# Layer means and variances as two fp32r products, with new program head, last norm and masks

**Trace summary.** How to read it: one execution, slowest core, us unless ns; L and a number is a source line. 1 busy time by engine, 2 the same in 40 slices (tenths; PEclk the granted TensorE clock), 3 DMA queues, 4 the chain that set the end, 5 groups by cost and what they waited for, 6 DMA issues and landing times.

```text
span 872.3 us, 10788 instructions
## 1 busy us (share of the span) xinstructions
PE 829.6 (95%) x3732; PEld 576.8 (66%) x3736; DVE 699.8 (80%) x1039; ACT 632.9 (73%) x823; POOL 25.1 (3%) x41
## 2 busy tenths in 40 slices
...
DMA packets 10364, 23.97 MB, mean 27 GB/s; under 512 B 1182, under 2 KB 2120, under 8 KB 9544
## 3 DMA queue, kind: packets, MB, share of 16 engines
...
## 4 chain that ended last, share of the span: by engine, by line
PE 90%; DVE 5%; ACT 3%; issue 1%; DMA 1%; POOL 0%; ACTq 0%; DVEq 0%
PE bank L1255 18%; PE bank L1256 18%; PE bank L1257 18%; PE bank L1279 6%; PE bank L1386 3%; PE bank L1353 3%; PE bank L1283 3%; PE bank L1286 3%; PE bank L1362 3%; PE bank L1373 2%; PE bank L1502 2%; PE bank L1324 1%; PE bank L1435 1%; PE bank L1399 1%; PE bank L1345 1%
## 5 line engine op out<-in xcount | busy, mean ns | idle before, releaser
L806 ACT ACT_TABLE_LOAD x92 | 118.0, 1283 | 1.6
L1255 PE MATMUL bank<-x1l,W1h 128*128 128x512 f32 x256 | 111.3, 435 | 0.2 <-DVE Y L916 0.2
L1255 PE MATMUL bank<-hl,W2h 128*128 128x512 f32 x256 | 109.5, 428 | 0.1
L651 ACT ACTIVATE HF<-bank,allvec 128x512 f32<-128x512 f32 x128 | 83.0, 685 | 34.9 <-PE bank L1257 27.4
L1256 PE MATMUL bank<-hh,W2l 128*128 128x512 f32 x256 | 100.5, 393 | 0.0
L1256 PE MATMUL bank<-x1h,W1l 128*128 128x512 f32 x256 | 100.5, 392 | 0.0
L1257 PE MATMUL bank<-hh,W2h 128*128 128x512 f32 x256 | 100.3, 392 | 0.0
L1257 PE MATMUL bank<-x1h,W1h 128*128 128x512 f32 x256 | 100.3, 392 | 0.0
L1255 PE MATMUL bank<-xl,WAh 128*128 128x512 f32 x192 | 82.6, 430 | 13.5 <-DVE xl L836 11.7
L946 DVE TENSOR_TENSOR hl<-HF,hh 128x1024 fp32r<-128x1024 f32 x64 | 80.4, 1255 | 2.2
L1256 PE MATMUL bank<-xh,WAl 128*128 128x512 f32 x192 | 77.0, 401 | 0.0
...
## 6 DMA issues: line engine op xcount, KB each, us to landing
...
```

Of the source, the lines that this page charges most:

```text
L651: act.activation(HF[:, j % 2, f % 2], slot(f"U{f}", L, t), ACT.Gelu_apprx_tanh, bias=col(L, "b1", f)).then_inc(S["h"], 1)
L806: act.preload_act_table_set(need)
L1255: pe.matmul(out, wh, l, start=start, stop=False)
```

**Starting point.**

| what | value |
|---|---|
| median of 3 runs | 872.68 us (871.9 to 874.23) |
| the profiled execution's own time | 874.05 us |
| its span in the trace | 872.3 us |
| TensorE busy | 829.6 us (95%) |
| VectorE busy | 699.8 us (80%) |
| ScalarE busy | 632.9 us (73%) |
| GpSimd busy | 25.1 us (3%) |
| share of TensorE in the chain that ended last | 90% |
| first matmul starts at | 11.69 us |
| matmul starts from then to 16.94 us, and after it | 0.43 us apart, then 0.23 us apart |
| VectorE's first work (waits for the vectors' load) | 8.67 us |
| last norm: first square at / last multiply ends at | 854.75 / 869.15 us |
| TensorE busy in 830 to 850 us / 850 to 873 us | 14.91 of 20 / 7.69 of 23 us |

**Computes.**

```python
for i in range(4):                                   # 4 layers, x is (2, 1024, 256)
    residual = x
    Q = elu(x @ Wq[i] + bq[i]) + 1.0;  K = elu(x @ Wk[i] + bk[i]) + 1.0
    v = x @ Wv[i] + bv[i]
    KV = einsum('nsh,nsh->nh', K, v);  Ksum = sum(K, axis=1)
    V = Q * KV[:, None, :] / (Q * Ksum[:, None, :] + 1e-06)
    a = gelu(gelu(V @ Wo[i] + bo[i]))
    x = _ln(a + residual, ln1_s[i], ln1_b[i])        # mean and variance over 256 features
    residual = x
    f = gelu(gelu(x @ W1[i] + b1[i]) @ W2[i] + b2[i])
    x = _ln(f + residual, ln2_s[i], ln2_b[i])        # and again
x = _layernorm(x0 + x)
x = _layernorm(x + cross_attention(x, ctx))          # 16 heads, 77 keys
# routed block: the 128 best of 1024 tokens of each sequence, causal attention and a SwiGLU
x = _layernorm(x + routed(x))                        # the last norm
```

**Modification.** The row sum of each layer norm (and, for the variance, the sum of squares) is now split as the other operands are: ScalarE copies it to fp32r (steps rhi, shi), GpSimd subtracts that to make the remainder (rlo, slo), and TensorE adds the product of the remainder and that of the high part. The sum of squares stands in place in the first half of the squares, and both its parts and those of the row sum lie in buffers that held others before.

The program head: the constants made from the bias vectors move from VectorE's first work to a step `pm` behind three subtractions; the loads are reordered over the two DMA queues (the output weights on SyncE's, the first W1 on ScalarE's behind the inputs); ScalarE's list begins with the K weights ahead of the input; and 20 products of the 1/256 matrix with itself stand ahead of TensorE's list. The last norm has buffers of its own for each tile of a sequence, and its sum of squares moves from GpSimd to VectorE. The causal mask goes into PSUM with one bf16 product of 512 columns for each bank instead of four fp32 products of 128. The step lists of all engines and the PSUM banks are laid out anew.

```diff
@@ ScalarE, layers
+            if step in ("rhi1", "rhi2"):
+                after(act, f"rs{k}", u)
+                act.activation(SHI[k][:, :], RS[k][:, :], ACT.Copy).then_inc(S[f"rhi{k}"], 1)
+            if step in ("shi1", "shi2"):
+                after(act, f"ss{k}", u)
+                act.activation(QHI[k][:, :], SQ[k][:, 0], ACT.Copy).then_inc(S[f"shi{k}"], 1)
@@ VectorE, layers
-                after(dve, f"var_mm{k}", u - 1)
-                dve.tensor_tensor(SS[k][:, :], SQ[k][:, 0], SQ[k][:, 1], ALU.add).then_inc(S[f"ss{k}"], 1)
+                dve.tensor_tensor(SQ[k][:, 0], SQ[k][:, 0], SQ[k][:, 1], ALU.add).then_inc(S[f"ss{k}"], 1)
@@ GpSimd, layers
+            if step in ("rlo1", "rlo2"):
+                after(pool, f"rhi{k}", u)
+                pool.tensor_tensor(SLO[k][:, :], RS[k][:, :], SHI[k][:, :].bitcast(F32),
+                                   ALU.subtract).then_inc(S[f"rlo{k}"], 1)
+            if step in ("slo1", "slo2"):
+                after(pool, f"shi{k}", u)
+                pool.tensor_tensor(QLO[k][:, :], SQ[k][:, 0], QHI[k][:, :].bitcast(F32),
+                                   ALU.subtract).then_inc(S[f"slo{k}"], 1)
@@ TensorE, layers
-                after(pe, f"rs{n}", u)
-                pe.matmul(out, ones_inv[:, :], RS[n][:, :], start=True, stop=True).then_inc(S[f"mean_mm{n}"], 1)
+                after(pe, f"rlo{n}", u)
+                pe.matmul(out, ones_inv[:, :].bitcast(F32R), SLO[n][:, :], start=True, stop=False)
+                pe.matmul(out, ones_inv[:, :].bitcast(F32R), SHI[n][:, :], start=False,
+                          stop=True).then_inc(S[f"mean_mm{n}"], 1)
...
-                after(pe, f"ss{n}", u)
-                pe.matmul(out, ones_inv[:, :], SS[n][:, :], start=True, stop=True).then_inc(S[f"var_mm{n}"], 1)
+                after(pe, f"slo{n}", u)
+                pe.matmul(out, ones_inv[:, :].bitcast(F32R), QLO[n][:, :], start=True, stop=False)
+                pe.matmul(out, ones_inv[:, :].bitcast(F32R), QHI[n][:, :], start=False,
+                          stop=True).then_inc(S[f"var_mm{n}"], 1)
@@ TensorE, causal mask and head
-                    for h in range(HB):
-                        pe.matmul(two("f.mask", b, n)[:, g, h * P:(h + 1) * P], ident[:, :], causal[:, :], start=(h == 0),
-                                  stop=False)
+                    pe.matmul(two("f.mask", b, n)[:, g].rearrange("p (h k) -> p h k", k=P), ident16[:, :],
+                              causal16[:, None, :].to_broadcast([P, HB, P]), start=True, stop=False)
...
+        for _ in range(WARM):          # WARM = 20
+            pe.matmul(bank[:, 7, 0:P], ones_inv[:, :], ones_inv[:, :], start=True, stop=True)
@@ last norm: ScalarE, VectorE (GpSimd's own step is gone)
-                if g:
-                    fafter(act, "ss", b, g)
-                act.activation(final[b][0][:, :, :], Rf[b][:, g], ACT.Square).then_inc(FS["sqr"], 1)
+                act.activation(final[b][g][0][:, :, :], Rf[b][:, g], ACT.Square).then_inc(FS["sqr"], 1)
...
-                Z0, Z2 = final[b][2:]
+                Z0, Z2 = final[b][g][1:]
                 fafter(act, "var_mm", b, g + 1)
-                if g:
-                    fafter(act, "out", b, 3 * g)
...
+            if step == "ss":
+                SQf = final[b][g][0]
+                fafter(dve, "sqr", b, g + 1)
+                dve.tensor_tensor(SQf[:, 0], SQf[:, 0], SQf[:, 1], ALU.add).then_inc(FS["ss"], 1)
```

More of the change, by code:

```diff
@@ new lines @@
+    V0:02 O1:00 O0:01 O1:01 K1:03 V1:02 V0:03 Q0:03 mean1:00 V1:03 Q1:03 mean1:01 var1:00 O0:02 O1:02 O0:03
+    O1:03 U0:00 U1:00 var1:01 U2:00 U3:00 mean1:02 D0:00 U4:00 U5:00 U6:00 U7:00 D1:00 var1:02 D2:00 mean1:03
+    D3:00 U0:01 U1:01 U2:01 U3:01 U4:01 U5:01 D0:01 mean2:00 D1:01 U6:01 U7:01 var1:03 D2:01 var2:00 D3:01 U0:02
+    U1:02 U2:02 U3:02 U4:02 U5:02 D0:02 U6:02 mean2:01 D1:02 U7:02 K0:10 K1:10 D2:02 var2:01 U0:03 D3:02 V0:10
+    V1:10 Q0:10 Q1:10 K0:11 K1:11 V0:11 mean2:02 V1:11 U1:03 U2:03 U3:03 U4:03 U5:03 U6:03 D0:03 U7:03 O0:10
@@ new lines @@
+    O1:10 var2:02 D1:03 Q0:11 Q1:11 D2:03 mean1:10 D3:03 K0:12 K1:12 Q0:12 var1:10 Q1:12 V0:12 V1:12 O0:11 O1:11
+    U0:10 U1:10 U2:10 U3:10 mean2:03 U4:10 mean1:11 U5:10 D0:10 U6:10 var2:03 D1:10 U7:10 D2:10 var1:11 D3:10
+    K0:13 K1:13 Q0:13 V0:13 V1:13 Q1:13 U0:11 mean2:10 U1:11 U2:11 U3:11 O0:12 O1:12 U4:11 var2:10 D0:11 U5:11
+    D1:11 U6:11 mean1:12 U7:11 O0:13 O1:13 K0:20 Q0:20 Q1:20 V0:20 var1:12 K1:20 D2:11 V1:20 mean1:13 D3:11
+    U0:12 U1:12 U2:12 U3:12 U4:12 var1:13 mean2:11 U5:12 D0:12 U6:12 U7:12 D1:12 var2:11 D2:12 U0:13 U1:13 D3:12
@@ new lines @@
+    U2:13 U3:13 K0:21 K1:21 U4:13 mean2:12 Q0:21 Q1:21 V0:21 V1:21 D0:13 var2:12 U5:13 U6:13 U7:13 O0:20 O1:20
+    D1:13 O0:21 D2:13 O1:21 mean1:20 D3:13 V0:22 V1:22 K0:22 var1:20 K1:22 mean1:21 Q0:22 Q1:22 mean2:13 U0:20
+    U1:20 U2:20 var2:13 U3:20 U4:20 U5:20 U6:20 D0:20 U7:20 var1:21 D1:20 K0:23 K1:23 V0:23 V1:23 Q0:23 Q1:23
+    D2:20 U0:21 D3:20 U1:21 U2:21 U3:21 O0:22 O1:22 mean2:20 O0:23 U4:21 U5:21 U6:21 D0:21 var2:20 U7:21
+    mean1:22 D1:21 O1:23 D2:21 D3:21 var1:22 mean1:23 K0:30 K1:30 V0:30 Q0:30 mean2:21 Q1:30 V1:30 U0:22 U1:22
@@ new lines @@
+    U2:22 U3:22 var2:21 U4:22 U5:22 U6:22 D0:22 U7:22 D1:22 var1:23 D2:22 K0:31 K1:31 Q0:31 Q1:31 V0:31 V1:31
+    U0:23 U1:23 D3:22 U2:23 U3:23 U4:23 U5:23 O0:30 O1:30 mean2:22 D0:23 U6:23 U7:23 D1:23 mean1:30 var2:22
+    O0:31 O1:31 D2:23 D3:23 var1:30 K0:32 Q0:32 Q1:32 V0:32 V1:32 mean2:23 K1:32 c.kp:00 mean1:31 U0:30 U1:30
+    U2:30 U3:30 U4:30 U5:30 U6:30 D0:30 var2:23 c.bp:00 D1:30 U7:30 D2:30 var1:31 D3:30 K0:33 K1:33 V0:33 V1:33
+    Q0:33 Q1:33 mean2:30 c.kp:01 U0:31 U1:31 U2:31 U3:31 U4:31 U5:31 U6:31 O0:32 O1:32 D0:31 var2:30 D1:31 O0:33
@@ new lines @@
+    O1:33 mean1:32 D2:31 c.vp:00 U7:31 c.vp:01 c.vp:02 c.vp:03 var1:32 c.vp:04 D3:31 c.vp:10 c.vp:11 mean1:33
+    c.vp:12 c.vp:13 c.vp:14 U0:32 U1:32 U2:32 U3:32 var1:33 mean2:31 D0:32 U4:32 D1:32 U5:32 U6:32 U7:32
+    c.mean0:00 var2:31 D2:32 U0:33 D3:32 U1:33 U2:33 U3:33 c.var0:00 U4:33 U5:33 D0:33 U6:33 mean2:32 c.q:00
+    c.mean0:10 c.s:00 U7:33 c.s:01 D1:33 c.var0:10 c.s:02 c.fifth:00 c.t:00 D2:33 c.s:03 var2:32 c.t:01 c.t:02
+    D3:33 c.q:01 c.q:10 c.s:04 c.s:05 c.t:03 c.q:11 c.s:06 c.mean0:20 mean2:33 c.fifth:01 c.t:04 c.den:00 c.s:07
@@ new lines @@
+    c.pv:00 c.s:10 c.t:05 c.t:06 c.t:07 c.s:11 c.var0:20 c.s:12 c.pv:01 c.fifth:10 c.den:01 var2:33 c.t:10
+    c.s:13 c.q:20 c.q:21 c.o:00 c.s:14 c.t:11 c.t:12 c.s:15 c.t:13 c.o:01 c.s:16 c.fifth:11 c.t:14 c.den:10
+    c.t:15 c.s:17 c.s:20 c.pv:10 c.s:21 c.t:16 c.t:17 c.mean0:30 c.var1:00 c.s:22 c.fifth:20 c.t:20 c.den:11
+    c.pv:11 c.t:21 c.var0:30 f.tx:00 f.tx:01 c.t:22 c.s:23 c.o:10 c.o:11 c.t:23 c.s:24 c.s:25 c.q:30 c.s:26
+    c.s:27 c.den:20 c.var1:10 c.fifth:21 c.t:24 c.q:31 c.s:30 c.pv:20 c.s:31 f.sc:00 c.t:25 c.t:26 f.sc:01
@@ new lines @@
+    c.t:27 f.tx:02 c.s:32 f.col:00 c.den:21 c.fifth:30 c.t:30 c.s:33 c.t:31 c.s:34 c.t:32 c.pv:21 c.t:33 c.s:35
+    c.fifth:31 c.t:34 f.tx:03 c.den:30 c.s:36 c.s:37 f.rank:00 f.rank:01 f.rank:02 c.o:20 c.pv:30 f.rank:03
+    c.t:35 c.t:36 c.t:37 f.rank:04 f.rank:05 f.rank:06 c.pv:31 f.rank:07 c.den:31 f.oh:00 c.o:21 f.ga:00 c.o:30
+    f.ms:00 c.var1:20 c.o:31 f.qk:00 f.v:00 f.mask:00 c.var1:30 f.sc:10 f.s:00 f.tx:10 f.mask:01 f.s:01 f.sc:11
+    f.tx:11 f.tx:12 f.col:10 f.tp:00 f.tx:13 f.tp:01 f.rank:10 f.rank:11 f.pv:00 f.pv:01 f.rank:12 f.rank:13
@@ L84 @@
+    f.rank:14 f.rank:15 f.rank:16 f.rank:17 f.ao:00 f.oh:10 f.ms:01 f.ga:10 f.f1:00 f.ms:10 f.f2:00 f.f1:01
+    f.f2:01 f.qk:10 f.v:10 f.mask:10 f.mask:11 f.s:10 f.s:11 f.dn:00 f.tp:10 f.tp:11 f.pv:10 f.pv:11 f.sct:00
+    f.sct:01 f.ao:10 f.sct:02 f.sct:03 f.ms:11 f.var:00 f.f1:10 f.f2:10 f.f1:11 f.var:01 f.f2:11 f.dn:10
+    f.sct:10 f.sct:11 f.sct:12 f.sct:13 f.var:02 f.var:03
     """)
 ACT_ORDER = steps_of("""
[L86 removed]
@@ L112 @@
-    c.dinv:30 c.exp:37 c.fifth:31 c.pt:37 c.dinv:31 f.oh:00 c.sq1:20 f.xs:00 f.rstd:00 c.rstd1:20 c.sq1:30
-    f.q:00 c.rstd1:30 f.srow:10 f.xn:10 f.xn:11 f.exp:00 f.srow:11 f.exp:01 f.pt:00 f.xn:12 f.pt:01 f.xn:13
-    f.x1sq:00 f.rstd:01 f.silu:00 f.silu:01 f.oh:10 f.xs:10 f.rstd:10 f.square:00 f.square:01 f.q:10 f.zguess:00
-    f.zguess:01 f.exp:10 f.exp:11 f.pt:10 f.pt:11 f.x1sq:10 f.rstd:11 f.silu:10 f.silu:11 f.square:02
-    f.square:03 f.zguess:02 f.zguess:03
+    wk:00 xh:00 wq:00 wv:00 xh:01 kexp:00 w1a:00 w1b:00 qexp:00 xh:02 kexp:01 qexp:01 w2:00 xh:03 vexp:00
@@ new lines @@
+    vexp:01 qexp:02 kexp:02 go:00 go:01 rhi1:00 wk:10 kexp:03 rhi1:01 sq1:00 qexp:03 shi1:00 wv:10 wq:10 vexp:02
+    rstd1:00 sq1:01 vexp:03 x1h:00 go:02 shi1:01 h0:00 rhi1:02 rstd1:01 h1:00 sq1:02 h2:00 go:03 shi1:02 h3:00
+    x1h:01 rhi1:03 rstd1:02 sq1:03 gd:00 h0:01 shi1:03 rhi2:00 h1:01 h2:01 sq2:00 shi2:00 h3:01 x1h:02 rstd1:03
+    rstd2:00 gd:01 h0:02 xh:10 h1:02 h2:02 rhi2:01 sq2:01 h3:02 x1h:03 shi2:01 kexp:10 rstd2:01 gd:02 xh:11
```

(94 more changed lines are left out.)

159 lines of the change are left out of this document (38 added, 121 removed).

**Effect.** The kernel now needs 0.6% less time.

The changed kernel takes 867.63 us (median of 4 runs, 867.26 to 867.89) against 872.61 us before (4 runs, 871.9 to 874.23): ratio 0.994, 95% interval 0.9923 to 0.9957. It is 5 us faster, where 30 were forecast. The profiled execution took 867.56 us, its span is 865.8 us.

The account below looks back on a forecast made before the run. TensorE was taken to bound the layers, the latency chain the last 23 us. Gains of 17 (norm products) + 3 (masks) + 3.5 (last norm) + 2.5 (head) + 4 (lists) = 30 us gave 842 us, 8 in 10 between 829 and 858.

Parts of the forecast that it names:

- the price of the split: Layer norms: 64 ScalarE copies (39 us), 64 GpSimd subtractions (about 1.34 us each, engine idle), chains about 4 us longer.
- a longer chain for each norm: Each norm's chain becomes about 4 us longer through copy and subtraction, which the interleaving of tiles must hide.
- the saving on TensorE: Norm means and variances: two fp32r products (0.46 us) replace one fp32 (0.86 us), 0.40 us each for 64, 25 us together.
- the 17 us: Norm products: gain expected after some 8 us of the 25 us TensorE saving come back as waits.
- 8 us of waits: Layers: some 8 us of the 25 us saved were expected to come back as TensorE waits.
- its slower case: Longer norm chains exposed in half of 32 norms, 16 x 4 = 64 us against 32 gained, about 905 us; slower: 0.04.
- 88 to 91% of ScalarE's time in the layers: Layers: 64 copies of 0.61 us, 39 us, would lift ScalarE to about this share of the stretch.
- masks 3: Causal masks: 32 fp32 products become 8 wide ones, at most 5 us, of which about 3 on the path.
- last norm 3.5: Program's end: separate buffers save about 2 us, the sum on VectorE and earlier second square about 1.5 more.
- head 2.5: Program's start: about 1.3 us from VectorE's earlier start, up to 2.4 us from 20 warming products, half counted.
- lists 4: Reordered tail lists may add some us; 4 us stand in the sum.
- the half that was counted: Head: 20 idle products might raise the clock, up to 2.4 us; half counted as they end well before the first load lands.

**Why the prediction was wrong.**

The main cause: GpSimd's 64 subtractions stop VectorE. (GpSimd takes the row sums and sums of squares minus their fp32r copies, the remainders that TensorE multiplies.) With them VectorE's busy time rose from about 704 to 747 us for the same work, and where they are done with no product waiting for them the kernel takes 867.2 us, with them left out 842.9. With fills of the same length that read nothing in their place, and every wait kept, it takes 844.9 us and VectorE is busy for 707.6. Those 20 to 24 us take back what two cheap products in place of a dear one save. TensorE's granted clock explains little of it: its mean was 0.985 in the changed kernel and 0.988 without the subtractions, by estimate at most 3 us.

The step that failed is the price of the split. The prediction counted 64 ScalarE copies, a longer chain for each norm, and GpSimd as "idle", needing 1.34 us for one subtraction. It put the cost to VectorE at nothing, without giving a reason. But work on the idle engine was not free here beside a VectorE that is 88% busy (211.2 of 240 us): a VectorE sum that takes 0.69 us alone took 1.67 us when it began 0.19 us after a subtraction. The kernel before held the sign of it: two of its 64 subtractions hl<-HF,hh took 2.20 and 2.18 us in place of 1.22 (a mean of 1255 ns against a median of 1225), both while GpSimd was adding two chunks for the cross attention. Looking at the slowest of a group, not its mean, would have shown it.

What the prediction said of the products was right. It put the saving on TensorE at 25 us; the kernel with one fp32 product (865.7 us) has TensorE busy for 826.0 us, the one with two fp32r products and no subtractions (842.9 us) for 799.4. That is 26.6 us of work and 22.8 us of time, more than the 17 us that were expected to reach the end. With the chain of each norm kept at its length by the fills it is some 18 us (0.9697 of before, against 0.9909), close to the 17.

The longer chain was the prediction's main worry (8 us of waits, and the whole of its slower case). With the subtractions replaced by fills of the same length that read nothing, and every wait kept, the kernel took 844.9 us (0.9697 of before), against 842.9 without them (0.9649): some 4 us. The interleaving of tiles hides nearly all of it. ScalarE's copies were not measured by themselves; the 842.9 us were reached with all 64 of them (ScalarE busy for 647.1 us). They were forecast to fill 88 to 91% of ScalarE's time in the layers, and from 400 to 640 us it was 80% (193.1 of 240 us), without the subtractions 83% (198.0): the copies took the 39.9 us in all that were forecast, but the new lists have fewer loads of ScalarE's function tables (78 and 100.1 us, before 92 and 118.0).

The rest of the change was forecast at 13 us (masks 3, last norm 3.5, head 2.5, lists 4). Put back to one fp32 product the kernel gained 8.2 us (873.9 to 865.7), so the sum was some 5 us too high. That the kernel with the fills, 844.9 us, comes out near the forecast 842 is in part luck: the products brought a little more than was counted and the rest less. Inside it:
- The last norm went from 14.4 us (854.75 to 869.15) to 10.7 us (851.96 to 862.63): 3.7 us, as forecast. The second tile's chain no longer waits for the first, and the table load that stood at 858.32 is out of the stretch.
- The masks' busy time fell from 7.9 to 2.2 us of TensorE, 5.7 us, where at most 5 of work were forecast. What of it reached the end was not measured by itself.
- The head started TensorE's first real product at 10.47 us, not 11.69, and its products 0.23 us apart from the second one on, where before they were 0.43 apart until 16.94 us. So in this execution the warming products worked, better than the half that was counted. It was not sure: in the profiled execution with the subtractions done but not waited for, TensorE was idle for 2.86 us behind the warming products, not 1.35, the granted clock was 0.50 (1.2 GHz) from 11.8 to 15.0 us, and the products there stood 0.43 us apart. And the gain is spent soon: from 45 us on TensorE waits, and the first layer result was done at 125.0 us, before at 124.6 (with the fp32 products put back 123.5, without the subtractions 121.6).
- The lists do not account for the difference between 842.9 and 867 us, since both kernels share them. With the fp32 products put back the layers still end at 685.9 us, 13 us later than before, and the part behind them is 21 us shorter (178.2 against 199.6). Four more steps of the cross attention (c.s:12, c.fifth:10, c.den:01, c.pv:01) stand ahead of the layers' last variance in the new list, which moves work from one part to the other; how the remainder divides was not tried.

The Trainium skill describes this contention in "SBUF — State Buffer", section "Who interferes with whom": VectorE and GpSimd share one pair of ports, a VectorE instruction with two SBUF inputs contends with a GpSimd instruction that reads SBUF and not with one that only writes, and a cast, copy or tensor_scalar in a two-port mode contends too. The traces here agree: of VectorE's instructions that overlapped the subtractions and other GpSimd work, 38 of 73 with two SBUF inputs became longer, 16 of 33 casts and single-input ones and none of 58 that read PSUM; against fills that read nothing 0 of 80 with two SBUF inputs, and 13 of 35 casts and single-input ones.

The same page of the Trainium skill, "SBUF — State Buffer", says in the section "SBUF: two separate sides" that whichever starts first, the GpSimd instruction or such a VectorE one, gets the pair for the whole instruction and the other blocks. The pairs in the timeline agree: the sum that began at 427.73 us ended 0.55 us after the subtraction of 427.54 was done, and the subtraction that began at 596.91, 0.04 us behind a VectorE addition of 1.22 us, took 2.34 us.
